# Reordering VectorE's steps in the edge pass of a two-layer graph attention kernel

## The chip, the cores and the metric
The kernel runs on one core of a Trainium2 chip. The metric is the device time of one launch in microseconds: the median of several runs. Engines are TensorE (PE), VectorE (DVE), ScalarE (ACT), GpSimd (POOL) and the DMA queues, of which SyncE (SP) and GpSimd issue most.

## The reference
Node features `x` (20000 x 512) go through a layer norm, two GATv2 attention layers over 10,000 edges and 20,000 self loops, a residual, a second layer norm and a small feed-forward part with merged weights. The part that matters here is one attention layer:

```python
def _gatv2(x, src, dst, Wl, bl, Wr, br, att, bias):
    xl = (x @ Wl + bl).reshape(N, H, C)
    xr = (x @ Wr + br).reshape(N, H, C)
    e = jax.nn.leaky_relu(xl[src] + xr[dst], NEG_SLOPE)
    logits = jnp.einsum('ehc,hc->eh', e, att)
    m = jax.ops.segment_max(logits, dst, num_segments=N)
    p = jnp.exp(logits - m[dst])
    s = jax.ops.segment_sum(p, dst, num_segments=N)
    alpha = p / s[dst]
    out = jax.ops.segment_sum(xl[src] * alpha[..., None], dst, num_segments=N)
    return out.reshape(N, H * C) + bias
```

`src` and `dst` are the edges with one self loop per node appended; H = 4 heads, C = 128.

## The kernel before
The program is a sequence of stages: a transform of all node tiles for layer 0 (which also orders the edges by destination), the edge pass of layer 0, the transform for layer 1, the edge pass of layer 1, and the feed-forward part. The change lies in the edge pass, `edge_pass(nc, layer, g)`, which runs twice.

An edge pass handles the sorted edges in T = 80 tiles of 128 rows, in groups of G = 5 tiles. Each engine has its own program, written as `pipeline(n, steps)`: for k going up, each step of the list is run, in the order of the list, for tile k + lead. So the list's order and the leads are the engine's program order, and semaphores tie the engines together. For tile t:

- GpSimd, `gather(t)`: two indirect DMAs bring the destination's rows `nv` (L642, 4 KB per row: features and transformed features) and the source's row `vs` (L644), into rings of R = 13.
- TensorE, `transposes(t)`: four 128x128 transposes of the features (L880); ScalarE copies them to SBUF (L676); `roots(t)`: eight matmul instructions with `wr` (L888) and one with the bias (L891) into `psR`.
- VectorE, `pair_sums(t)`: `psR` + `vs` (L746) and `psR` + `nv` (L747) into `z`, a ring of ZR = 3; one operand of each lies in PSUM.
- VectorE, `leaky(t)`: one scalar_tensor_tensor over 128x1024 of `z` (L752), max(0.2 z, z).
- VectorE, `product(t)`: the first half of `z` times `att` (L757); GpSimd, `product_own(t)`: the second half times `att` (L655), which waits for `leaky(t)`. Both read two operands from SBUF.
- VectorE, `logits(t)`: a reduce over `z` (L763), which waits for both products.
- Once per group: VectorE's `peaks` (L774 to L790), the running maxima; ScalarE's exponential (L683); VectorE's `sums_up` (L799 to L805). The small instructions in them each wait for the one before.
- ScalarE, `weigh(t)`: eight activations (L691, L694) into `w1`, `w2`; GpSimd, `add_own(t)`: an accumulating DMA adds `w2` to `w1` (L650); VectorE, `accumulate(t)`: the running sum `acc` (L815, a scalar_tensor_tensor over 512; on the first tile of a group four of 128, L820; L812 for tile 0), which waits for that DMA.
- ScalarE, `scale(t)` (L704), and SyncE's store (L625).

GpSimd's order per turn is product_own(k + 1), add_own(k - 6), gather(k + 7), so a product that comes late, or a gather that takes long, moves all that follows.

Of the kernel before, what the change touches and what calls it, by code (L numbers as in the profile page):

```python
# [28 lines left out]
G = 5  # L29
# [16 lines left out]
def pipeline(n, steps):  # L46

    for k in range(-max(a for _, a in steps), n):
        for step, ahead in steps:
            if 0 <= k + ahead < n:  # L50
                step(k + ahead)


def need(eng, sem, value):

    if value > 0:
        eng.wait_ge(sem, value)
# [498 lines left out]
def edge_pass(nc, layer, g):  # L556
# [3 lines left out]
    T, w = g["T"], g["w"]  # L560
# [12 lines left out]
    with ExitStack() as c:  # L573
# [148 lines left out]
        def _(dve):  # L722
            linked = 0

            def link(ins):
                nonlocal linked
                linked += 1
                ins.then_inc(s["chain"], 1)
                dve.wait_ge(s["chain"], linked)
# [11 lines left out]
            def pair_sums(t):  # L741
                u, b = t % R, t % ZR
                dve.wait_ge(got[u], got0[u] + 32 * (t // R + 1))
                dve.wait_ge(s["root"], t + 1)
                need(dve, s["logit"], t - ZR + 1)
                dve.tensor_tensor(z[:, b, 0, :], psR[t % 2][:, :], vs[:, u, :], ALU.add)  # L746
                dve.tensor_tensor(z[:, b, 1, :], psR[t % 2][:, :], nv[:, u, 1, :], ALU.add).then_inc(s["z"], 1)  # L747

            def leaky(t):
                b = t % ZR  # L750
                dve.wait_ge(s["z"], t + 1)
                dve.scalar_tensor_tensor(z[:, b, :, :], z[:, b, :, :], SLOPE, z[:, b, :, :], ALU.mult, ALU.max).then_inc(s["leaky"], 1)  # L752

            def product(t):
                b = t % ZR
                dve.wait_ge(s["leaky"], t + 1)
                dve.tensor_tensor(z[:, b, 0, :], z[:, b, 0, :], att[:, :], ALU.mult).then_inc(s["product"], 1)  # L757

            def logits(t):
                b, i = t % ZR, t // G  # L760
                dve.wait_ge(s["product"], t + 1)
                dve.wait_ge(s["product_own"], t + 1)
                dve.tensor_reduce(lg[:, i % 2, :, :, t % G], z[:, b, :, :].rearrange("p a (h c) -> p a h c", h=H), AX.X,  # L763
                                  ALU.add).then_inc(s["logit"], 1)

            def peaks(t):
                i, last = divmod(t, G)
                if last != G - 1:
                    return
                b, at = i % 2, i * G  # L770
                l, m, e = lg[:, b, :, :, :], peak[:, b, :, :], ex[:, b, :]
                factor = e[:, 2 * H * G:]
                dve.wait_ge(s["logit"], t + 1)
                link(dve.tensor_tensor(l[:, 1, :, :], l[:, 1, :, :], start_gap[:, at:at + G].unsqueeze(1).to_broadcast([P, H, G]),  # L774
                                       ALU.add))
                link(dve.tensor_tensor(m, l[:, 0, :, :], l[:, 1, :, :], ALU.max))
                if i:
                    link(dve.scalar_tensor_tensor(m[:, :, 0], top[:, i - 1, :, G - 1], gap[:, at:at + 1], m[:, :, 0],
                                                  ALU.add, ALU.max))
                link(dve.tensor_tensor_scan(flat(m), flat(gap4[:, i, :, :]), flat(m), -BIG, ALU.add, ALU.max))  # L780
                link(dve.tensor_tensor_scan(flat(top[:, i, :, :])[:, ::-1], flat(gap4_back[:, i, :, :])[:, ::-1], flat(m)[:, ::-1],
                                            -BIG, ALU.add, ALU.max))
                need(dve, s["weighted"], t - 2 * G + 1)
                dve.tensor_tensor(e[:, 0:2 * H * G].rearrange("p (a n) -> p a n", a=2), l.rearrange("p a h g -> p a (h g)"),
                                  flat(top[:, i, :, :]).unsqueeze(1).to_broadcast([P, 2, H * G]), ALU.subtract)
                if i:
                    dve.scalar_tensor_tensor(factor, top[:, i - 1, :, G - 1], gap[:, at:at + 1], top[:, i, :, 0],
                                             ALU.add, ALU.subtract).then_inc(s["bottom"], 1)
                else:
                    dve.memset(factor, -BIG).then_inc(s["bottom"], 1)  # L790

            def sums_up(t):
                i, last = divmod(t, G)
                if last != G - 1:
                    return
                b = i % 2
                e, q = ex[:, b, :], part[:, b, :, :]
                dve.wait_ge(s["exps"], i + 1)
                link(dve.tensor_tensor(flat(q), e[:, 0:H * G], e[:, H * G:2 * H * G], ALU.add))  # L799
                if i:  # L800
                    link(dve.tensor_tensor(carry[:, :], total[:, i - 1, :, G - 1], e[:, 2 * H * G:], ALU.mult))
                    link(dve.tensor_tensor(q[:, :, 0], q[:, :, 0], carry[:, :], ALU.add))
                link(dve.tensor_tensor_scan(flat(total[:, i, :, :]), flat(same4[:, i, :, :]), flat(q), 0.0, ALU.mult, ALU.add))
                need(dve, s["scaled"], t - 2 * G + 1)
                dve.reciprocal(inv[:, b, :, :], total[:, i, :, :]).then_inc(s["inverted"], 1)  # L805

            def accumulate(t):
# [9 lines left out]
                else:  # L817
                    dve.wait_ge(s["summed"], t)
                    for h in range(H):
# [2 lines left out]
                                                        ALU.mult, ALU.add)  # L822
                    last.then_inc(s["summed"], 1)

            lag = G + 2
            pipeline(T + lag, [(lambda t: leaky(t) if t < T else None, 2),
                               (lambda t: logits(t) if t < T else None, 1),
                               (lambda t: pair_sums(t) if t < T else None, 3),
                               (lambda t: product(t) if t < T else None, 2),
                               (lambda t: peaks(t) if t < T else None, 1),  # L830
                               (lambda t: sums_up(t - 1) if 1 <= t <= T else None, 1),
                               (lambda t: accumulate(t - lag) if t >= lag else None, 0)])

            dve.wait_ge(s["w_high"], 1)
# [38 lines left out]
        @block.tensor  # L873
        def _(pe):
            def transposes(t):
                u = t % R
                pe.wait_ge(got[u], got0[u] + 32 * (t // R + 1))
                need(pe, s["featT"], t - 1)
                for cc in range(KC):
                    last = pe.transpose(psT[t % 2][:, cc * P:(cc + 1) * P], nv[:, u, 0, cc * P:(cc + 1) * P], ident[:, :])  # L880
                last.then_inc(s["transposed"], 1)

            def roots(t):
                b = t % 2
                pe.wait_ge(s["featT"], t + 1)
                need(pe, s["z"], t - 1)
                for cc in range(KC):
                    pe.matmul(psR[b][:, :], nT[:, b, cc, :], wr[:, cc, :], start=(cc == 0), stop=False)  # L888
                if t == 0:
                    pe.wait_ge(s["ready"], 1)  # L890
                pe.matmul(psR[b][:, :], bias_ones[:, :], root_bias[:, :], start=False, stop=True).then_inc(s["root"], 1)  # L891

            pipeline(T, [(transposes, 6), (roots, 4)])
            pe.wait_ge(s["share_exps"], 2)
            for h in range(H):
                last = pe.transpose(psW[:, h * P:(h + 1) * P], share[:, h, :], ident[:, :])
            last.then_inc(s["share_T"], 1)
            pe.wait_ge(s["share_copied"], 1)
            pe.wait_ge(s["summed"], T)
            for h in range(H):  # L900
                last = pe.matmul(psA[:, h * C:(h + 1) * C], share_T[:, h, :], acc[:, (T - 1) % AR, h * C:(h + 1) * C],
                                 start=True, stop=True)
            last.then_inc(s["shared"], 1)


def flat(ap):
    return ap.rearrange("p h g -> p (h g)")
# [621 lines left out]
```

## Time and profile before

| what | value |
|---|---|
| median of 3 runs | 3031.74 us (3031.11 to 3032.36) |
| profiled execution, its own time | 3031.11 us |
| its span in the profile | 3029.4 us |
| VectorE busy over the span | 2517.6 us (83%) |
| TensorE busy | 2627.9 us (87%) |
| GpSimd busy | 1318.7 us (44%) |
| granted TensorE clock, mean | 0.936 |

The two edge passes lie at about 540 to 1050 us and 1585 to 2095 us of the span. The rest is outside the change. The kernel's time is the span and about 1.7 us around it. "Busy" of an engine counts an instruction from its start to its end, so a wait inside an instruction is in it.

### The profile page before, as it was taken

What the parts mean: (1) busy time and instruction counts of PE and PEld (TensorE: products, weight loads), DVE (VectorE), ACT (ScalarE), POOL (GpSimd) and SP (SyncE); (2) the same over time, 40 slices, a digit from 0 to 9 for tenths busy, and PEclk for the clock granted to TensorE, in tenths of its full rate; (3) what the DMA queues carried; (4) which work ended last, traced back from release to release, by engine and by line L of the source; (5) the groups of instructions that cost most, each with busy time, mean ns of one, the idle gap of its engine ahead of it and who ended that gap; (6) DMA issues with size and microseconds to landing.
All of it is one profiled execution on the core that took longest, in us unless ns stands there. A gap on an engine that the chain in (4) does not pass through costs nothing. (4 is left out here: it accounts for less than half of the span.)

```text
span 3029.4 us, 41062 instructions
## 1 busy us (share of the span) xinstructions
PE 2627.9 (87%) x11205; PEld 1800.7 (59%) x11205; DVE 2517.6 (83%) x5677; ACT 1696.8 (56%) x4291; POOL 1318.7 (44%) x1218
## 2 busy tenths in 40 slices
PE   6999999788888089999988888861899999969997
PEld 5777777333333078888864333320688888846665
DVE  7989998699999466677757999994988888469997
ACT  3545555277777433333323777774778877525554
POOL 0012220688887133333327888862333333014443
PEclk8999999899999599999999999985899999989998
DMA  8989999588887488888756888875999999469999
GB/s 321 341 305 320 319 324 339 185 233 240 236 240 209 116 274 276 268 269 264 263 200 205 235 240 239 241 188 169 386 357 354 348 345 346 148 176 252 249 252 158
DMA packets 332704, 789.73 MB, mean 261 GB/s; under 512 B 55118, under 2 KB 55664, under 8 KB 322266
## 3 DMA queue, kind: packets, MB, share of 16 engines
q1 hardware_dynamic: 220440, 540.20, 51.1%
q0 software_dynamic: 109584, 243.11, 33.4%
q10 hardware_dynamic: 2452, 3.79, 0.4%
q8 instruction: 93, 1.52, 0.2%
q14 instruction: 135, 1.11, 0.1%
HBM read 469.66 MB, written 329.28 MB: 264 GB/s over the span
## 5 line engine op out<-in xcount | busy, mean ns | idle before, releaser
L888 PE MATMUL bank<-wr,nT_e 128*128 128x512 f32 x1280 | 607.0, 619 | 0.5 <-DVE z_e L747 0.5
L1045 PE MATMUL bank<-whi,t_hi 128*128 128x512 f32 x1256 | 524.9, 418 | 23.9 <-DVE t_lo L406 23.9
L1047 PE MATMUL bank<-whi,t_lo 128*128 128x512 f32 x1256 | 499.3, 398 | 0.0
L1046 PE MATMUL bank<-wlo,t_hi 128*128 128x512 f32 x1256 | 498.9, 397 | 0.0
L888 PEld LDWEIGHTS bank<-wr,nT_e 128*128 128x128 f32 x1280 | 243.2, 200 | 250.5 <-issue 250.5
L912 POOL DMA_INDIRECT vin<-touched,node_slot x157 | 172.7, 1100 | 336.2 <-DMA vin<-rows 328.8
L912 POOL DMA_INDIRECT g_vin<-touched,node_slot x157 | 174.6, 1112 | 327.1 <-DMA g_xin<-in_x 303.7
L642 POOL DMA_INDIRECT nv_e<-rows,dst_row x160 | 209.9, 1312 | 175.5 <-POOLq L81 129.8
L1045 PEld LDWEIGHTS bank<-whi,t_hi 128*128 128x128 f32 x1256 | 237.9, 189 | 74.0 <-issue 17.4
L984 ACT CAST t_hi<-bank 128x512 fp32r<-128x512 f32 (+1 forms) x157 | 91.8, 585 | 329.7 <-PE bank L1047 329.6
L1047 PEld LDWEIGHTS bank<-whi,t_lo 128*128 128x128 f32 x1256 | 237.9, 189 | 58.8
L1046 PEld LDWEIGHTS bank<-wlo,t_hi 128*128 128x128 f32 x1256 | 238.5, 190 | 45.0
L1404 POOL DMA_DIRECT2D out<-f_y x157 | 135.8, 869 | 293.6 <-DVE f_y L1440 293.6
L1237 PE MATMUL bank<-g_hi,whi 128*128 128x512 f32 (+1 forms) x640 | 263.0, 411 | 0.0
L1239 PE MATMUL bank<-g_lo,whi 128*128 128x512 f32 (+1 forms) x640 | 251.7, 393 | 0.0
L1238 PE MATMUL bank<-g_hi,wlo 128*128 128x512 f32 (+1 forms) x640 | 251.0, 392 | 0.0
L655 POOL TENSOR_TENSOR z_e<-z_e,v_att 128x512 f32<-128x512 f32 x160 | 206.4, 1290 | 70.8 <-DVE z_e L752 70.4
L1013 DVE TENSOR_TENSOR t_lo<-bank,t_hi 128x512 fp32r<-128x512 f32 (+1 forms) x157 | 108.2, 689 | 154.4 <-PE bank L1047 154.4
L880 PE MATMUL bank<-ident,nv_e 128*128 128x128 f32 x640 | 111.7, 300 | 138.4 <-DMA vs_e<-rows,src_row 138.0
L296 POOL DMA_INDIRECT ordered<-pair,place x79 | 76.6, 969 | 352.4 <-DVE place L458 352.4
L691 ACT ACTIVATE w_e<-vs_e,ex_e 128x128 f32<-128x128 f32 x640 | 204.3, 391 | 34.0 <-DVE acc_e L815 18.1
L676 ACT COPY nT_e<-bank 128x512 f32<-128x512 f32 x160 | 93.6, 585 | 229.7 <-PE bank L891 180.2
(245 smaller groups left out, 6293.1 us busy)
## 6 DMA issues: line engine op xcount, KB each, us to landing
rows<-t_row SPq DMA_DIRECT2D x312, 512.0 KB, 4.4
w_e<-w_e POOLq DMA_DIRECT2D x160, 256.0 KB
touched<-done_e SPq DMA_DIRECT2D x160, 256.0 KB
xin<-in_x SPq DMA_DIRECT2D x156, 256.0 KB, 4.7
xTin<-in_xT SPq DMA_DIRECT2D x156, 256.0 KB
vin<-rows SPq DMA_DIRECT2D x156, 256.0 KB, 4.0
g_vin<-rows SPq DMA_DIRECT2D x156, 256.0 KB
g_xin<-in_x SPq DMA_DIRECT2D x156, 256.0 KB
```

What stands on the lines that cost most here:

```text
L642: pool.indirect_dma_start(nv[:, u, :, :].rearrange("p a d -> p (a d)"), None, whole, bass.IndirectOffsetOnAxis(g["dst_row"][:, t:t + 1].bi ...
L655: pool.tensor_tensor(z[:, b, 1, :], z[:, b, 1, :], att[:, :], ALU.mult).then_inc(s["product_own"], 1)
L691: act.activation(w1[:, b, h * C:(h + 1) * C], vs[:, u, h * C:(h + 1) * C], ACT.Copy, scale=probs[:, 0, h, t % G:t % G + 1])
L888: pe.matmul(psR[b][:, :], nT[:, b, cc, :], wr[:, cc, :], start=(cc == 0), stop=False)
L912: pool.indirect_dma_start(to, None, g["touched"][layer][:, :], bass.IndirectOffsetOnAxis(g["node_slot"][0:r, t:t + 1].bitcast(U32), 0), bo ...
L1045: pe.matmul(ps, hi[:, cc, :], whi[:, cc, :], start=(cc == 0), stop=False)
L1046: pe.matmul(ps, hi[:, cc, :], wlo[:, cc, :], start=False, stop=False)
L1047: last = pe.matmul(ps, lo[:, cc, :], whi[:, cc, :], start=False, stop=(cc == KC - 1))
L1237: pe.matmul(psG[cc][:, 0:n], whi[:, k, cols], hi[:, b, k, 0:n], start=(k == 0), stop=False)
L1238: pe.matmul(psG[cc][:, 0:n], wlo[:, k, cols], hi[:, b, k, 0:n], start=False, stop=False)
L1239: last = pe.matmul(psG[cc][:, 0:n], whi[:, k, cols], lo[:, b, k, 0:n], start=False, stop=(k == KC - 1))
L1404: pool.dma_start(out[t * P:t * P + r, :], y[0:r, u, :], accum_op=ALU.add).then_inc(added[u], 16)
```

## The change
VectorE's list in the edge pass gets another order and other leads, its lag goes from G + 2 to G + 3, and TensorE's two leads each go down by one.

```diff
-            lag = G + 2
-            pipeline(T + lag, [(lambda t: leaky(t) if t < T else None, 2),
-                               (lambda t: logits(t) if t < T else None, 1),
-                               (lambda t: pair_sums(t) if t < T else None, 3),
-                               (lambda t: product(t) if t < T else None, 2),
-                               (lambda t: peaks(t) if t < T else None, 1),
-                               (lambda t: sums_up(t - 1) if 1 <= t <= T else None, 1),
+            lag = G + 3
+            pipeline(T + lag, [(lambda t: pair_sums(t) if t < T else None, 2),
+                               (lambda t: product(t) if t < T else None, 1),
+                               (lambda t: leaky(t) if t < T else None, 2),
+                               (lambda t: logits(t) if t < T else None, 0),
+                               (lambda t: peaks(t) if t < T else None, 0),
+                               (lambda t: sums_up(t - 1) if 1 <= t <= T else None, 0),
                                (lambda t: accumulate(t - lag) if t >= lag else None, 0)])
...
-            pipeline(T, [(transposes, 6), (roots, 4)])
+            pipeline(T, [(transposes, 5), (roots, 3)])
```

## Rows read from the trace of the kernel before

**Rows 1.** Windows: stretch, its length, busy per engine (count), clock, DMA share, GB/s.
```profile
592.00:986.00 394.00, 334.86 (x923) 148.71 (x921) 389.12 (x639) 296.64 (x938) 330.30 (x279) 0.97 0.85 229
```

**Rows 2.** Groups of the whole span: count | busy us, mean ns | idle before.
```profile
L757 DVE TENSOR_TENSOR z_e<-z_e,v_att 128x512 f32<-128x512 f32 x160 | 144.8, 905 | 0.0
```

**Rows 3.** Timeline of VectorE, first pass: start us, duration us, instruction.
```profile
698.24 1.22 DVE L752 SCALAR_TENSOR_TENSOR z_e<-z_e 128x1024 f32<-128x1024 f32 x1
...
702.29 0.17 DVE L799 TENSOR_TENSOR part_e<-ex_e 128x20 f32<-128x20 f32 x1
...
703.32 0.67 DVE L815 SCALAR_TENSOR_TENSOR acc_e<-acc_e,same,w_e 128x512 f32<-128x512 f32 x1
703.91 1.22 DVE L752 SCALAR_TENSOR_TENSOR z_e<-z_e 128x1024 f32<-128x1024 f32 x1
...
708.63 1.22 DVE L752 SCALAR_TENSOR_TENSOR z_e<-z_e 128x1024 f32<-128x1024 f32 x1
709.77 1.21 DVE L763 TENSOR_REDUCE lg_e<-z_e 128x8 f32<-128x1024 f32 x1
710.90 0.68 DVE L746 TENSOR_TENSOR z_e<-bank,vs_e 128x512 f32<-128x512 f32 x1
...
712.09 0.68 DVE L757 TENSOR_TENSOR z_e<-z_e,v_att 128x512 f32<-128x512 f32 x1
712.69 0.74 DVE L815 SCALAR_TENSOR_TENSOR acc_e<-acc_e,same,w_e 128x512 f32<-128x512 f32 x1
713.35 1.21 DVE L752 SCALAR_TENSOR_TENSOR z_e<-z_e 128x1024 f32<-128x1024 f32 x1
...
716.81 1.79 DVE L757 TENSOR_TENSOR z_e<-z_e,v_att 128x512 f32<-128x512 f32 x1
718.52 1.12 DVE L820 SCALAR_TENSOR_TENSOR acc_e<-acc_e,ex_e,w_e 128x128 f32<-128x128 f32 x4
...
723.63 0.17 DVE L774 TENSOR_TENSOR lg_e<-lg_e,start_gap 128x20 f32<-128x20 f32 x1
...
725.03 0.74 DVE L815 SCALAR_TENSOR_TENSOR acc_e<-acc_e,same,w_e 128x512 f32<-128x512 f32 x1
725.69 1.22 DVE L752 SCALAR_TENSOR_TENSOR z_e<-z_e 128x1024 f32<-128x1024 f32 x1
...
727.96 0.68 DVE L746 TENSOR_TENSOR z_e<-bank,vs_e 128x512 f32<-128x512 f32 x1
```

**Rows 4.** Timeline of GpSimd, the same stretch.
```profile
703.58 1.26 POOL L644 DMA_INDIRECT vs_e<-rows,src_row  x1 [0.30 <-issue]
705.21 1.27 POOL L655 TENSOR_TENSOR z_e<-z_e,v_att 128x512 f32<-128x512 f32 x1 [0.37 <-DVE z_e L752]
...
709.25 1.44 POOL L644 DMA_INDIRECT vs_e<-rows,src_row  x1 [0.30 <-issue]
710.70 1.31 POOL L655 TENSOR_TENSOR z_e<-z_e,v_att 128x512 f32<-128x512 f32 x1
...
713.24 2.23 POOL L642 DMA_INDIRECT nv_e<-rows,dst_row  x1 [0.30 <-issue]
715.77 0.97 POOL L644 DMA_INDIRECT vs_e<-rows,src_row  x1 [0.30 <-issue]
716.75 1.29 POOL L655 TENSOR_TENSOR z_e<-z_e,v_att 128x512 f32<-128x512 f32 x1
...
719.27 1.03 POOL L642 DMA_INDIRECT nv_e<-rows,dst_row  x1 [0.30 <-issue]
```

**Rows 5.** Timeline of TensorE, the same stretch.
```profile
720.67 1.11 PE L880 MATMUL bank<-ident,nv_e 128*128 128x128 f32 x4 [2.22 <-DMA vs_e<-rows,src_row]
721.58 4.72 PE L888 MATMUL bank<-wr,nT_e 128*128 128x512 f32 x8
726.23 0.49 PE L891 MATMUL bank<-root_bias_e,bias_ones 33*128 33x512 f32 x1
...
727.14 3.60 PE L888 MATMUL bank<-wr,nT_e 128*128 128x512 f32 x8
```

## The prediction

> **What bounds the kernel now.** The change touches only the two edge passes, so I first cut the trace to one of them. The table of windows [rows 1] is for the stretch of the first pass in which pair sums and accumulation both run. VectorE is busy 389.1 of 394.0 us, TensorE 334.9, GpSimd 330.3, ScalarE 296.6. VectorE's program order is the schedule: whatever makes one of its instructions longer makes the pass longer.
>
> The list of groups then shows that "busy" hides waiting [rows 2]. L757 multiplies 128x512 elements; a clean one, at 712.09, takes 0.68 us [rows 3], yet the mean of 160 is 0.905. The excess is 160 x 0.225 = 36.0 us. The timeline shows where it sits: L757 at 716.81 takes 1.79 us, and beside it GpSimd's product L655 runs from 716.75 to 718.04 [rows 3, 4]. Both read two operands from SBUF. L757 ends 0.56 us after L655 does. Its delay is 1.79 - 0.68 = 1.11, which is (end of the product - start of L757) - 0.12. The excess is thus 36.0 / 1.11 = 32.4 such stalls, about one per group of five tiles.
>
> The third view is GpSimd's own order: product, add issue L650, gather L642, gather L644, product. Why is the product late once a group? The gathers stretch: L642 at 713.24 takes 2.23 us, L644 0.97 to 1.44 [rows 4]. Set beside VectorE they end at fixed distances: 715.47 is 0.91 after the end of L752 (714.56), 710.69 is 0.84 after the end of the L752 of 708.63 (709.85), 704.84 is 0.85 after the end of the L815 of 703.32 (703.99). So a gather needs something about 0.12 us after its start that a VectorE instruction with two SBUF operands holds to its end; undisturbed it takes 0.97 (L644) or 1.03 (L642, at 719.27). The reduce L763 and the pair sums L746/L747 (one operand from a PSUM bank) hold nothing: products run beside them at normal length.
>
> The Trainium skill says the first half of this (SBUF — State Buffer, "Who interferes with whom"): a VectorE instruction with two SBUF inputs contends with a GpSimd instruction that reads SBUF, and the one that starts first blocks the other fully. The 1.79 us row agrees.
>
> **A check of the method on the order before.** VectorE's starts give the costs of a turn [rows 3]: two pair sums 1.19 (710.90 to 712.09), L757 0.60, leaky 1.14 (708.63 to 709.77), reduce 1.13, add 0.66 (712.69 to 713.35): 4.72. Once per group come 1.40 for the peaks (723.63 to 725.03), 1.03 for the sums (702.29 to 703.32) less 0.07 since the add behind them takes 0.59, 0.39 for the four-part add (1.05 for 0.66: the 1.12 of 718.52 less the 0.07 by which the next instruction starts early), and one stall of 1.11. Sum 23.60 + 1.40 + 0.96 + 0.39 + 1.11 = 27.46; measured from leaky to leaky, 698.24 to 725.69: 27.45.
>
> **The change, part by part.** *TensorE's (5, 3) for (6, 4):* only the difference of the two leads orders its queue, and that stays 2. The instruction stream is the same one: 0 us.
>
> *Lag and leads on VectorE:* renumbered by one, the order before is sums(3) L757(2) peaks(1) add(-7) leaky(3) reduce(2); after it is sums(3) L757(2) leaky(3) reduce(1) peaks(1) add(-7). No instruction is added or removed. Leaky moves ahead of the add, the reduce comes one tile later and ahead of the peaks. The add keeps its distance to the peaks and to GpSimd's and ScalarE's tiles.
>
> What moves is who stands beside the product. It starts 0.08 after leaky's end (705.13, 705.21) and runs about 1.29. Before, it lay over the reduce and the pair sums, which it doesn't hurt, and had until L757 to finish. After, it lies over the reduce, and right behind the reduce comes a two-operand instruction in every turn: the add, the peaks' first or the sums' first.
>
> I lay out one group, clock at zero at each turn's first pair sum. L757 runs 1.19 to 1.87, leaky 1.79 to 3.01, reduce from 2.93, next instruction at 4.06. GpSimd [rows 4]: product at 3.09 if it is free, L642 2.54 after the product's start (710.70 to 713.24, the add's issue lies between), 0.30 between gathers, product 0.01 after L644.
> - Sums turn: product 3.09 to 4.38, stall 4.38 - 4.06 - 0.12 = 0.20; turn 4.06 + 0.20 + 1.03 + 0.59 = 5.88. L642 at 5.63 meets the add (to 5.96), ends 6.86; L644 at 1.28 of the next turn meets L757 (to 1.87), ends 2.72: product on time.
> - First plain turn: stall 0.20, turn 4.92. L642 falls at 0.71 of the next turn, free, ends 1.74; L644 at 2.04 meets leaky, which now stands there, and ends 3.01 + 0.85 = 3.86. Product 3.87 to 5.16.
> - Second plain turn: stall 5.16 - 4.06 - 0.12 = 0.98, turn 5.70. GpSimd hangs on the same product's end, so L642 is again at 0.71 and the next product at 3.87.
> - Four-part turn: stall 0.98, turn 4.06 + 0.98 + 1.05 = 6.09. L642 at 0.32, L644 at 1.65; it asks at 1.77, 0.02 before leaky starts. If it wins, it ends 1.87 + 0.85 = 2.72, product on time.
> - Peaks turn: the peaks now wait for the reduce just issued, about 0.10 (estimate: its tail of 0.08 and a little for the semaphore). Stall 0.10, turn 4.16 + 0.10 + 1.40 + 0.66 = 6.32.
>
> Sum 28.91, against 27.45: +1.46 a group. Turns with both leaky and add are 70 per pass (k from 8 to 77), 14 groups, 28 in all: +40.9 us. Outside them: the 32.4 - 28 = 4.4 stalls of the lead-in go (-4.9); one reduce per pass is no longer done in the start's idle time while TensorE is behind (+2 x 1.13 = +2.3); getting into and out of the pattern costs some three late products of 1.0 (estimate, +3). Sum +41.3.
>
> Bounds. That a scalar_tensor_tensor (L815, L820) is stalled by the product is in no row. Upper bound: like L757, 0.98 when late. Lower bound: nothing. I take the upper: L752 and L815 hold the gathers off exactly as L757's kind does, so they use the same thing. With nothing, the group is 26.75 to 27.72 (rival B).
>
> What may be late next is TensorE. The slowest tile of a group has its last matmul end at 726.72 and its pair sum start at 727.96 [rows 3, 5]. In the new order the gather's issue ends at 3.86 of a turn and the pair sums that hang on it start three turns after that turn's start: 5.88 + 4.92 + 5.70 = 16.5, so 12.6 us remain. Landing 3.93 (716.74 to 720.67), transposes and matmuls 6.05 (to 726.72): 10.0. It fits, and a longer turn leaves more. GpSimd's product has a whole turn more until its reduce, the accumulating DMA some 4 us more until its add. No new wait there.
>
> **Rivals.**
> - *A, the close race lost:* leaky beats L644 in the four-part turn, the peaks turn meets a late product: 0.88 for 0.10, group 29.69, 28 x 0.78 = 21.8 more: 3095. For it: L642 at 713.24 lost such a race by 0.01; against: L644 at 703.58 got in ahead of an L752 0.33 after it. 0.02 is less than my layout can tell.
> - *B, the other side, faster:* only two-operand tensor_tensor instructions (L757, peaks, sums) wait for the product, L815 and L820 don't. Then the plain turns are 4.72, the four-part one 5.11, and with products on time for the peaks 4.72 + 4.72 + 5.11 + 6.32 + 5.88 = 26.75, -0.70 a group, -19.6, -2.6 outside: 3009. If products drift late the peaks turn has 0.97 more and B ends at 3036. It decides below a stall of 0.26 a turn on average for the adds of the three turns that have nothing ahead of them: 3 x 0.26 is what 27.45 has over 26.75, with the 2.6 outside shared out over 28.
> - *C, no gather is held up in the new places:* every product is on time, stalls of 0.20: 4.92 + 4.92 + 5.31 + 6.32 + 5.88 = 27.35, -2.8 - 2.6: 3026. Against it stand the three gathers above. The same section of the Trainium skill would have it so: it infers that a tensor_tensor doesn't slow descriptor generation. The 2.23 and 1.44 us rows speak against that here.
> - *D, TensorE's clock:* it idles 2.22 us ahead of one tile a group, and the eight matmuls then take 4.72 for 3.60, part of them at 1.2 GHz [rows 5]; over the stretch it was granted 0.97 of the full clock [rows 1]. With turns of 5.8 it idles more. A tile wholly at half the clock would take twice the 3.60, and with its transposes some 4.5 us more than at full clock; one such per group would outrun the 2.6 us to spare by about 2: 28 x 2 = 56 more, 3128.
> - *The change doesn't do what it says:* true for the TensorE part, 0 us.
>
> **How the numbers follow.** Forecast 45%, A 28%, B 8% (5 faster, 3 not), C 4%, D 6%, and 9% for other patterns of late products, mostly slower and between 3040 and 3110. The profiled execution took 3031.1; + 41.3 = 3072.4, and the median of the runs is 0.6 above it: 3073. From 3040 to 3100 lie the forecast, A and half the rest, about 8 in 10; B, C, D are left out. The forecast's own range is 3060 to 3085. Less than 0.2%, 6 us, can't be told from no change. Faster 0.07, same 0.05, slower 0.88.
>
> **What will show it.** L757 back to 0.68 in all turns; L815 and L820's first part at 1.7 in the turns after the first plain one and at 0.9 in the others; L774 or L799 lengthened a little; L644 at about 1.8 in two turns of five; leaky to leaky over five turns 28.9. I am wrong if L815 stays at 0.74 beside a running L655 (B), if products start right at leaky's end in every turn (C), or if pair sums wait for TensorE (D).

## The result, and the profile after

The changed kernel takes 3087.25 us (median of 4 runs, 3083.90 to 3088.62) against 3032.05 for the kernel before beside it: 55.2 us or 1.8% slower, ratio 1.0177 with a 95% interval of 1.0165 to 1.0190. The forecast was 3073 in a range of 3040 to 3100, rival A was 3095. The time fell in the range, which had been made wide enough for rival A, and between the two; it is 2 us outside the forecast's own range of 3060 to 3085. The pattern in the trace is rival A's.

The program order of TensorE is the same in both kernels, instruction by instruction. The whole difference is VectorE's order and what follows from it. The windows table of the first pass, for the stretch in which pair sums and accumulation both run (it is 415 us long now, 394 before) [rows 1]; columns as there:

```profile
592.00:1007.00 415.00, 344.90 (x927) 151.30 (x927) 409.51 (x637) 289.08 (x922) 338.81 (x279) 0.96 0.83 216
```

VectorE is again busy nearly all the time (409.5 of 415.0), TensorE's busy time went up by 10 us and its clock is 0.96 for 0.97. (The two stretches are not equally long.) Rival D, TensorE becoming the bound, did not come: VectorE's waits of over 0.1 us ahead of a pair sum all lie in the first 46 us of a pass. What grew is the length of VectorE's own instructions. Groups of the whole span, after (count | busy us, mean ns | idle before):

```profile
L815 DVE SCALAR_TENSOR_TENSOR acc_e<-acc_e,same,w_e 128x512 f32<-128x512 f32 x128 | 120.2, 939 | 24.7 <-DMA w_e<-w_e 24.0
...
L757 DVE TENSOR_TENSOR z_e<-z_e,v_att 128x512 f32<-128x512 f32 x160 | 112.3, 702 | 0.0
...
L820 DVE SCALAR_TENSOR_TENSOR acc_e<-acc_e,ex_e,w_e 128x128 f32<-128x128 f32 x120 | 56.1, 525 | 5.3 <-DMA w_e<-w_e 5.3
...
L774 DVE TENSOR_TENSOR lg_e<-lg_e,start_gap 128x20 f32<-128x20 f32 x32 | 26.4, 826 | 1.1
...
L799 DVE TENSOR_TENSOR part_e<-ex_e 128x20 f32<-128x20 f32 x32 | 11.6, 362 | 2.5 <-ACT ex_e L683 2.5
```

and the three of before that were not needed until now:

```profile
L815 DVE SCALAR_TENSOR_TENSOR acc_e<-acc_e,same,w_e 128x512 f32<-128x512 f32 x128 | 92.9, 726 | 24.5 <-DMA w_e<-w_e 24.0
...
L820 DVE SCALAR_TENSOR_TENSOR acc_e<-acc_e,ex_e,w_e 128x128 f32<-128x128 f32 x120 | 33.8, 339 | 5.4 <-DMA w_e<-w_e 5.4
...
L774 DVE TENSOR_TENSOR lg_e<-lg_e,start_gap 128x20 f32<-128x20 f32 x32 | 5.3, 166 | 0.1
```

L757 is down from a mean of 905 ns [rows 2] to 702: its stalls are nearly gone, 32.5 us. In their place the adds L815 and L820 took 27.3 and 22.3 us more, the peaks' first instruction L774 21.1 us, and the sums' first, L799, has a mean of 362 ns where a clean one takes 170 [rows 3]. The wait moved from one instruction to four: 27.3 + 22.3 + 21.1 + 6.1 - 32.5 = 44.3 of the 55.5 us between the two spans.

VectorE's timeline over one group of five tiles, after, columns as in [rows 3]:

```profile
703.51 1.21 DVE L752 SCALAR_TENSOR_TENSOR z_e<-z_e 128x1024 f32<-128x1024 f32 x1
...
705.89 1.03 DVE L774 TENSOR_TENSOR lg_e<-lg_e,start_gap 128x20 f32<-128x20 f32 x1
...
712.87 0.34 DVE L799 TENSOR_TENSOR part_e<-ex_e 128x20 f32<-128x20 f32 x1
...
716.45 1.22 DVE L752 SCALAR_TENSOR_TENSOR z_e<-z_e 128x1024 f32<-128x1024 f32 x1
...
718.71 0.86 DVE L815 SCALAR_TENSOR_TENSOR acc_e<-acc_e,same,w_e 128x512 f32<-128x512 f32 x1
...
721.29 1.21 DVE L752 SCALAR_TENSOR_TENSOR z_e<-z_e 128x1024 f32<-128x1024 f32 x1
...
723.56 1.65 DVE L815 SCALAR_TENSOR_TENSOR acc_e<-acc_e,same,w_e 128x512 f32<-128x512 f32 x1
...
729.19 2.05 DVE L820 SCALAR_TENSOR_TENSOR acc_e<-acc_e,ex_e,w_e 128x128 f32<-128x128 f32 x4
...
732.96 1.21 DVE L752 SCALAR_TENSOR_TENSOR z_e<-z_e 128x1024 f32<-128x1024 f32 x1
```

and GpSimd's beside it, to be read against [rows 4]:

```profile
703.41 2.17 POOL L644 DMA_INDIRECT vs_e<-rows,src_row  x1 [0.30 <-issue]
705.56 1.31 POOL L655 TENSOR_TENSOR z_e<-z_e,v_att 128x512 f32<-128x512 f32 x1
...
711.91 1.27 POOL L655 TENSOR_TENSOR z_e<-z_e,v_att 128x512 f32<-128x512 f32 x1 [1.50 <-DVE z_e L752]
...
715.94 1.45 POOL L644 DMA_INDIRECT vs_e<-rows,src_row  x1 [0.30 <-issue]
717.76 1.27 POOL L655 TENSOR_TENSOR z_e<-z_e,v_att 128x512 f32<-128x512 f32 x1 [0.37 <-DVE z_e L752]
...
721.57 1.78 POOL L644 DMA_INDIRECT vs_e<-rows,src_row  x1 [0.30 <-issue]
723.36 1.29 POOL L655 TENSOR_TENSOR z_e<-z_e,v_att 128x512 f32<-128x512 f32 x1
```

Leaky to leaky over the five tiles is 732.96 - 703.51 = 29.45 us, against 27.45 before. Each turn can be read in turn:

- Plain turn with a product in time: L655 runs 717.76 to 719.03, L815 starts at 718.71 and takes 0.86 for 0.74.
- Plain turn with a late product: L644 starts at 721.57, leaky ends at 722.50, L644 ends 0.85 later and lets L655 go at 723.36, 0.20 us ahead of L815 at 723.56, which then takes 1.65. This is the late product of the layout, to some hundredths.
- Four-part turn: the same, L820's four parts take 2.05 for 1.12.
- Peaks turn: L644 starts at 703.41, leaky at 703.51. The gather does not get in: it takes 2.17 us and ends 0.86 after leaky's end (704.72). L655 starts at 705.56, and L774 takes 1.03 us for 0.17. The gather needs its turn 0.12 us after its start, at 703.53, and leaky is 0.02 ahead of that; the forecast had the gather in front by 0.02 us.
- Sums turn: product in time (711.91), L799 takes 0.34.

### The profile page after: what moved, and what is told of

The parts are those of the page before. It is cut to its first block and busy times, and to the rows that moved or that the text cites. A ratio compares the mean times of both kernels' runs of the same rounds, so it can differ in the third digit from the quotient of the medians.

```text
span 3084.9 us, 41062 instructions
## 1 busy us (share of the span) xinstructions
PE 2641.7 (86%) x11205; PEld 1800.3 (58%) x11205; DVE 2566.0 (83%) x5677; ACT 1689.2 (55%) x4291; POOL 1329.8 (43%) x1218
## 5 line engine op out<-in xcount | busy, mean ns | idle before, releaser
L888 PE MATMUL bank<-wr,nT_e 128*128 128x512 f32 x1280 | 614.3, 625 | 30.4 <-DVE z_e L747 29.9
L912 POOL DMA_INDIRECT vin<-touched,node_slot x157 | 165.8, 1056 | 342.4 <-DMA vin<-rows 334.4
L644 POOL DMA_INDIRECT vs_e<-rows,src_row x160 | 244.0, 1525 | 48.8 <-issue 48.8
L655 POOL TENSOR_TENSOR z_e<-z_e,v_att 128x512 f32<-128x512 f32 x160 | 205.5, 1284 | 100.5 <-DVE z_e L752 100.1
L642 POOL DMA_INDIRECT nv_e<-rows,dst_row x160 | 172.7, 1080 | 175.6 <-POOLq L81 129.9
```

Of the source, the lines that this page charges most:

```text
L642: pool.indirect_dma_start(nv[:, u, :, :].rearrange("p a d -> p (a d)"), None, whole, bass.IndirectOffsetOnAxis(g["dst_row"][:, t:t + 1].bi ...
L644: pool.indirect_dma_start(vs[:, u, :], None, halves, bass.IndirectOffsetOnAxis(g["src_row"][:, t:t + 1].bitcast(U32), 0)).then_inc(got[u], 16)
L655: pool.tensor_tensor(z[:, b, 1, :], z[:, b, 1, :], att[:, :], ALU.mult).then_inc(s["product_own"], 1)
L912: pool.indirect_dma_start(to, None, g["touched"][layer][:, :], bass.IndirectOffsetOnAxis(g["node_slot"][0:r, t:t + 1].bitcast(U32), 0), bo ...
```

## The experiments

Each run was timed beside the kernel before, on the same chip as it; the runs used three chips, and the median of the kernel before was 3033.1 to 3034.5 us on them. Ratios compare a run with the kernel before beside it. Measured ratios carry their 95% intervals.

**1 and 2. The product taken away.** GpSimd's product is cut to one column, in the order before and in the changed one. These two kernels leave out the multiplication of nearly all of the second half of `z` by `att`.

```diff
-                pool.tensor_tensor(z[:, b, 1, :], z[:, b, 1, :], att[:, :], ALU.mult)
+                pool.tensor_tensor(z[:, b, 1, 0:1], z[:, b, 1, 0:1], att[:, 0:1], ALU.mult)
```

> The order before, with GpSimd's product L655 cut to one column of 512 (so seven eighths... nearly all of the second half of z is left without att: that part of the computation is left out). Theory (the product stalls VectorE): no L757 of 1.8 us is left, 32 stalls of 1.11 us go, 3032 - 36 = 2996 us, five tiles take 26.35 us. Rival (VectorE's long L757 has another cause, such as the gathers): still a long L757 once a group, 3025 or more.

> The changed order, with the same cut of L655 to one column. Theory (all of the loss is stalls behind the product): L815, L820 and L774 back at 0.75, 1.12 and 0.17 us, five tiles at 26.45 us, 2.8 + 2.3 us above the order before with the same cut: about 3001 us. Rival 1 (the loss lies in the order itself: the peaks waiting for their reduce, the deferred reduce, TensorE or the gathers): the 55 us between the two orders stay, about 3050. Rival 2 (half of each): 3025.

Measured: 2997.4 us (ratio 0.9882, 0.9866 to 0.9899) and 3006.0 us (0.9909, 0.9893 to 0.9926). So 37 us of stalls go from the order before (36 expected) and 81 us from the changed one; of the 55 us between the two orders 8.6 are left, where 5 were expected. Groups of the changed order without the product:

```profile
L644 POOL DMA_INDIRECT vs_e<-rows,src_row x160 | 253.6, 1585 | 48.8 <-issue 48.8
...
L757 DVE TENSOR_TENSOR z_e<-z_e,v_att 128x512 f32<-128x512 f32 x160 | 108.7, 679 | 0.0
...
L815 DVE SCALAR_TENSOR_TENSOR acc_e<-acc_e,same,w_e 128x512 f32<-128x512 f32 x128 | 92.7, 724 | 24.6 <-DMA w_e<-w_e 24.0
...
L655 POOL TENSOR_TENSOR z_e<-z_e,v_att 128x1 f32<-128x1 f32 x160 | 33.0, 206 | 176.8 <-DVE z_e L752 176.3 <-issue 0.4
...
L774 DVE TENSOR_TENSOR lg_e<-lg_e,start_gap 128x20 f32<-128x20 f32 x32 | 5.8, 180 | 1.1
```

L815, L757 and L774 are at their clean lengths. And the gather L644 is as slow as ever, a mean of 1585 ns: it still waits for VectorE's two-operand instructions, but that costs nothing once no product stands behind it. The gathers hurt only through the product that they make late. The 8.6 us left are the order's own price: five tiles take 26.49 us here for 26.38 (pair sum to pair sum), from the first to the last pair sum the two passes take 4.1 us more, and from the last pair sum to the last accumulation the two passes take 3.7 us more (34.94 and 33.97 for 33.09 and 32.11). The peaks' wait for their reduce is in the first of these, and the deferred reduce most likely in the second; no run separates them.

**3. The race, given to the gather.** The changed kernel with one more instruction, a memset on a tile that is not used until the end of the pass, ahead of leaky in the peaks turn alone.

```diff
             def leaky(t):
                 b = t % ZR
                 dve.wait_ge(s["z"], t + 1)
+                if t % G == 1:
+                    dve.memset(share[:, 0, :], 0.0)
```

> The changed kernel with one short VectorE memset (128 columns of an unused tile, about 0.1 to 0.2 us) ahead of leaky in one turn of five, the peaks turn. Theory (rival A of the prediction: in that turn leaky beats the gather L644 to the reading port by some hundredths): the gather now gets in first, L644 goes from 2.17 to about 1.1 us, L774 from 1.03 to about 0.25, the turn from 7.1 to 6.4, so 28 x (0.77 - 0.15) = 17 us less: 3070 us although an instruction was added. Rival (the late product has another cause): the memset costs its own time, 3089 to 3092.

Measured: 3071.7 us (1.0128, 1.0113 to 1.0144), about 15 us faster than without the added instruction (3087.25 there; 0.49% by the two ratios). VectorE and GpSimd in that turn (L753 is the memset; lines behind it are numbered 2 higher):

```profile
815.62 0.68 DVE L759 TENSOR_TENSOR z_e<-z_e,v_att 128x512 f32<-128x512 f32 x1
816.27 0.17 DVE L753 MEMSET share_e<- 128x128 f32 x1
816.36 1.16 DVE L754 SCALAR_TENSOR_TENSOR z_e<-z_e 128x1024 f32<-128x1024 f32 x1
...
818.68 0.23 DVE L776 TENSOR_TENSOR lg_e<-lg_e,start_gap 128x20 f32<-128x20 f32 x1
```

```profile
816.12 1.03 POOL L644 DMA_INDIRECT vs_e<-rows,src_row  x1 [0.30 <-issue]
817.60 1.27 POOL L655 TENSOR_TENSOR z_e<-z_e,v_att 128x512 f32<-128x512 f32 x1 [0.45 <-DVE z_e L754]
```

L644 takes 1.03 for 2.17, the product is in time, L776 (the L774 of before) takes 0.23 for 1.03, and the group falls from 29.46 to 28.75 us. The forecast's own group was 28.91, without a memset; this one is shorter, memset included, since every turn came out some hundredths shorter than laid out. The late product of the peaks turn does come from that one hand-over.

**4. A third order, add ahead of the reduce.**

```diff
                                (lambda t: leaky(t) if t < T else None, 2),
+                               (lambda t: accumulate(t - lag) if t >= lag else None, 0),
                                (lambda t: logits(t) if t < T else None, 0),
                                (lambda t: peaks(t) if t < T else None, 0),
-                               (lambda t: sums_up(t - 1) if 1 <= t <= T else None, 0),
-                               (lambda t: accumulate(t - lag) if t >= lag else None, 0)])
+                               (lambda t: sums_up(t - 1) if 1 <= t <= T else None, 0)])
```

> A third order: the changed one with the add moved from behind the reduce, peaks and sums to ahead of the reduce. Theory: the add already holds the shared reading port when leaky ends, so the product waits for it and then lies over reduce and pair sums; L815 stays at 0.75 in every turn. Late products meet L757, and in the peaks and sums turns the peaks or sums. By the layout about 28.1 us for five tiles (27.7 to 28.6), between the two orders: 3047 us (3035 to 3065). Rival (what costs is that the peaks stand right behind their reduce, and leaky early): as the changed kernel, 3087.

Measured: 3074.4 us (1.0138, 1.0121 to 1.0155), outside the stated 3035 to 3065; five tiles take 29.02 us for the 28.1 expected. Half of the theory held: L815 stays at 0.74 to 0.75 in every turn, and the product is the one that waits for it. The four-part turn is where the estimate failed:

```profile
811.56 1.22 DVE L752 SCALAR_TENSOR_TENSOR z_e<-z_e 128x1024 f32<-128x1024 f32 x1
812.70 2.90 DVE L820 SCALAR_TENSOR_TENSOR acc_e<-acc_e,ex_e,w_e 128x128 f32<-128x128 f32 x4
815.53 1.21 DVE L763 TENSOR_REDUCE lg_e<-z_e 128x8 f32<-128x1024 f32 x1
```

```profile
812.85 1.03 POOL L644 DMA_INDIRECT vs_e<-rows,src_row  x1 [0.31 <-issue]
813.89 1.29 POOL L655 TENSOR_TENSOR z_e<-z_e,v_att 128x512 f32<-128x512 f32 x1
```

The four parts take 2.90 us together for the 1.12 of [rows 3], and that turn is 7.1 us long. Read one by one they take 0.34, 0.34, 2.12 and 0.34 us, so all of the loss lies in the third:

```profile
813.22 2.12 DVE L820 SCALAR_TENSOR_TENSOR acc_e<-acc_e,ex_e,w_e 128x128 f32<-128x128 f32 x1
```

The gather ends 0.85 us after the first part (813.04), so it got its turn between two parts, and the product follows it at once. The third part starts 0.67 us before the product does and yet ends 0.16 us after the product's end (815.18): it was held although it stands first in the record. This is so in 24 of the 30 groups of the two passes. The stated theory had no such wait.

**5. One part of the change alone: leaky early, the reduce left at its place.**

```diff
-            pipeline(T + lag, [(lambda t: leaky(t) if t < T else None, 2),
-                               (lambda t: logits(t) if t < T else None, 1),
-                               (lambda t: pair_sums(t) if t < T else None, 3),
+            pipeline(T + lag, [(lambda t: pair_sums(t) if t < T else None, 3),
                                (lambda t: product(t) if t < T else None, 2),
+                               (lambda t: leaky(t) if t < T else None, 3),
                                (lambda t: peaks(t) if t < T else None, 1),
                                (lambda t: sums_up(t - 1) if 1 <= t <= T else None, 1),
-                               (lambda t: accumulate(t - lag) if t >= lag else None, 0)])
+                               (lambda t: accumulate(t - lag) if t >= lag else None, 0),
+                               (lambda t: logits(t) if t < T else None, 2)])
```

> One part of the change alone: leaky moved ahead of peaks, sums and add, the reduce left where it was (two tiles ahead, last in the turn). Theory: in the plain turns the add holds the product off and nothing is lost, but in the peaks, sums and four-part turns the product gets in between two short instructions and stalls the next for up to 1.25 us: about 29.7 us for five tiles, 3090 us (3075 to 3105). Rival (the late reduce is what costs): as before or faster, 3032 or less.

Measured: 3069.6 us (1.0120, 1.0104 to 1.0137), outside the stated 3075 to 3105; five tiles take 28.57 us. The sign is the theory's: leaky early alone costs 35 us, so a loss needs no late reduce. (That the late reduce has only a small price of its own is shown by the runs without the product, not by this one.) The size was 20 us less than expected, since the stall expected in the peaks turn did not occur (6.19 us), and only the sums turn (7.36) carries one of over a microsecond:

```profile
706.13 1.89 DVE L803 TENSOR_TENSOR_SCAN total_e<-same,part_e 128x20 f32<-128x20 f32 x1
```

```profile
705.67 0.97 POOL L644 DMA_INDIRECT vs_e<-rows,src_row  x1 [0.30 <-issue]
706.65 1.30 POOL L655 TENSOR_TENSOR z_e<-z_e,v_att 128x512 f32<-128x512 f32 x1
```

It is the pattern of the four-part turn of run 4: L803, 0.20 us long when clean, starts 0.52 us ahead of a product that follows a gather at once, and ends only after it.

**6 and 7. GpSimd's order.** VectorE's order as before; the add's issue between the two gathers, or behind both.

```diff
             pipeline(T + G + 1, [(lambda t: product_own(t) if t < T else None, 1),
-                                 (lambda t: add_own(t - G - 1) if t > G else None, 0),
-                                 (lambda t: gather(t) if t < T else None, 7)])
+                                 (lambda t: gather(t) if t < T else None, 7),
+                                 (lambda t: add_own(t - G - 1) if t > G else None, 0)])
```

(For the run with the add between, `gather` is split into its two DMAs and the add's step stands between them.)

> The order before on VectorE; on GpSimd the add's issue L650 stands between the two gathers of a turn instead of ahead of them. Theory: the first gather's read then falls into the pair sums, which hold nothing, so GpSimd is late less often or by less: stalls of L757 of about 0.3 instead of 1.1 us, 26.8 us for five tiles, 3013 us (3000 to 3025). Rival (GpSimd is late because its own work fills the turn): no change within 0.3%, 3032.

> The order before on VectorE; on GpSimd the add's issue stands behind both gathers. Theory: the first gather's read falls into the pair sums, the second meets the add: a smaller gain than with the add between, 27.2 us for five tiles, 3025 us (3010 to 3040). Rival: no change, 3032.

Measured: 3024.1 us (0.9969, 0.9957 to 0.9981) and 3015.3 us (0.9935, 0.9921 to 0.9949). Both are faster than before, but the ranking came out the other way: the stall with the add between is 0.36 us in two turns of five, 27.07 us for five tiles. With the add behind both, the groups fall into two kinds, 26.45 and 28.0 us, and the kind changes within one pass. The trace shows the branch in one turn:

```profile
1717.16 2.62 POOL L644 DMA_INDIRECT vs_e<-rows,src_row  x1 [0.30 <-issue]
...
1745.18 1.47 POOL L644 DMA_INDIRECT vs_e<-rows,src_row  x1 [0.30 <-issue]
```

The same gather L644 in the same turn of two groups: at 1717.16, 1.89 us after the turn's first pair sum (1715.27), it takes 2.62 us, to 0.84 after the end of leaky; at 1745.18, 1.92 after the pair sum of 1743.26, it takes 1.47, to 0.85 after the end of the add ahead of leaky. The product behind the first is issued late, and stalls follow in the next two turns.

**8 and 9. A gap for the hand-over.** The memset of run 3, now in the order before, ahead of leaky in the turn in which L642 takes 2.23 us [rows 4]; and the same in the run with the add behind both gathers.

```diff
             def leaky(t):
                 b = t % ZR
                 dve.wait_ge(s["z"], t + 1)
+                if t % G == 4:
+                    dve.memset(share[:, 0, :], 0.0)
```

> The order before, with the same short memset (165 ns by the run race_won, 0.14 us on VectorE's path) ahead of leaky in the turn of each group in which the gather L642 takes 2.23 us. Theory (the gather is passed over when leaky follows the add without a gap, and gets in when a gap is left): L642 ends at the add's end, the next product is in time, no L757 of 1.8 us in the steady groups; 27.46 + 0.14 - 1.11 = 26.5 us for five tiles, 28 x 0.97 = 27 us less, 3007 us (3002 to 3014). Rival (the gather's wait has another cause, and GpSimd is late by its own work): the 28 memsets add 4 us, 3038.

> The run gather_gather_add (GpSimd issues both gathers and then the add) with the same memset. Theory: its groups of 28.0 us come from the gather L644 passed over between add and leaky in that same turn, so they all fall to about 26.6; 26.6 against 27.46 in 28 groups, 24 less: 3010 us (3004 to 3016), and the runs spread less. Rival (the two patterns have another cause): as before with 4 us more, 3019.

Measured: 3008.7 us (0.9921, 0.9907 to 0.9934) and 3001.2 us (0.9898, 0.9883 to 0.9913). The first lies in its stated range; the second is 3 us below its own (3004 to 3016), and its executions spread by 6.7 us, hardly less than the 7.4 without the memset, where less had been expected. One instruction of 165 ns in 32 turns takes 24.5 us off the kernel before. GpSimd in run 8, the turn with the gap, and VectorE beside it (L753 is the memset):

```profile
791.63 1.10 POOL L642 DMA_INDIRECT nv_e<-rows,dst_row  x1 [0.30 <-issue]
...
794.02 1.31 POOL L655 TENSOR_TENSOR z_e<-z_e,v_att 128x512 f32<-128x512 f32 x1
```

```profile
791.09 0.74 DVE L817 SCALAR_TENSOR_TENSOR acc_e<-acc_e,same,w_e 128x512 f32<-128x512 f32 x1
791.80 0.17 DVE L753 MEMSET share_e<- 128x128 f32 x1
791.89 1.16 DVE L754 SCALAR_TENSOR_TENSOR z_e<-z_e 128x1024 f32<-128x1024 f32 x1
...
795.29 0.68 DVE L759 TENSOR_TENSOR z_e<-z_e,v_att 128x512 f32<-128x512 f32 x1
```

L642 ends at 792.73, 0.90 after the add's end (791.83) instead of after leaky's. The product runs 794.02 to 795.33, and L757 (L759 here), from 795.29, is clean: 0.68 us. The memset does two things at once: it makes leaky start later, so that L642 starts 0.25 us ahead of it where it was 0.11, and it leaves a gap. Run 8 doesn't separate them. In run 9 the gathers that had been passed over already started 0.54 to 0.57 us ahead of leaky, and there the order of the starts can't have been what failed. The groups of the two runs take 26.42 and 26.5 us. The last is the best version found, 1.0% under the kernel before; it has a mean L757 of 701 ns.

## Why the prediction came out as it did

- *What bounds the pass, and that its excess is stalls behind the product:* shown. Without the product the kernel before loses 37 us, 36.0 had been read off L757's mean.
- *TensorE's leads are no change:* shown, its program is the same.
- *A scalar_tensor_tensor waits for the product as L757 does:* shown, and rival B with it refuted. In size the stall is (end of the product - start) - 0.2, not - 0.12: 0.12 us in time (0.20 in the layout), 0.91 when late (0.98). This term was 0.07 to 0.08 a turn too large. Where the prediction lists what will show it, it puts L820's first part at 1.7 us in such a turn; by its own stall of 0.98 on a part of 0.34 it should read 1.3, and 1.26 is measured.
- *Gathers make the product late in the turns after the first plain one:* shown. The turns were laid out at 5.88, 4.92, 5.70, 6.09 and, by rival A, 7.10; they measure 5.85, 4.85, 5.64, 6.03 and 7.10. Rival C, with no gather held up, is refuted.
- *The step that failed is the four-part turn's race,* "If it wins, it ends 1.87 + 0.85 = 2.72, product on time". L644 starts at 1.69 of the turn, not 1.65, and leaky goes first. By the layout's own arithmetic the oversized stall is what turned it: with 0.91 for 0.98 the four-part turn is 6.03 us instead of 6.09, GpSimd's gathers, which hang on the product of that turn, fall that much later into the next (L642 at 0.36, not 0.32), and L644 needs its turn at 1.81 where leaky starts at 1.80. Run 3 shows that this one hand-over is what divides 28.9 from 29.5. The prediction called it too close to tell and gave the losing side 28 in 100, yet the number that it stands on, 3073, is that of the winning side. That the time lies in the stated range is owed to the range, which took in both outcomes.
- *Outside the groups:* rival A's 28 x 2.24 was too much by some 6 us, because the five turns came out 0.23 us shorter than laid out (29.46 for 29.69). The last group of each pass is shorter still (27.84 and 27.85 us), since the gathers stop seven tiles before the end; the layout counted it in full. From the first to the last pair sum the two passes grew by 25.3 and 26.5 us; 3.7 of the 55.5 us between the spans lie outside them. From the last pair sum to the last accumulation the passes take 35.06 and 34.08 us for 33.26 and 32.28, 3.6 more in all; the rest cancels out. The prediction had 2.3 for the deferred reduce there and an estimated 3 for getting in and out of the pattern.
- *Rival D, TensorE late:* not seen, as above.

The rule of the Trainium skill that a two-operand VectorE instruction and a GpSimd instruction that reads SBUF block each other fully (SBUF — State Buffer, "Who interferes with whom") is borne out for scalar_tensor_tensor too (L815 at 1.65 us for 0.74). The same section has the one that starts first go first. That held where L815 started ahead of the product in run 4 and kept its 0.74 to 0.75 us. By the starts in the record it did not hold for a waiting gather, nor for an instruction that starts just ahead of a product that follows a gather (both below), and the runs decide.

## What to carry to other kernels

When an engine is busy 99% of the time, compare the mean of each of its instructions with its shortest: stalls inside instructions are busy time. If GpSimd reads SBUF beside VectorE, write down for one period which VectorE instructions have two SBUF operands and where GpSimd's instruction falls, its DMA issues too; an order that looks neutral can put that instruction ahead of every one of them. And where two engines in a tight rhythm meet within hundredths of a microsecond, don't trust the layout's winner: leave a gap on purpose, as here, where 0.14 us in one turn of five saved 24.5 us in all.

## What the runs showed of the hardware that was not expected

A gather that is waiting for VectorE's two-operand instruction isn't sure of its turn when the next such instruction follows without a gap. In the run without the product, in the changed order, L644 starts ahead of leaky by 0.5 us and is still passed over:

```profile
786.69 2.58 POOL L644 DMA_INDIRECT vs_e<-rows,src_row  x1 [0.30 <-issue]
```

```profile
786.60 0.68 DVE L757 TENSOR_TENSOR z_e<-z_e,v_att 128x512 f32<-128x512 f32 x1
787.20 1.22 DVE L752 SCALAR_TENSOR_TENSOR z_e<-z_e 128x1024 f32<-128x1024 f32 x1
```

It ends at 789.27, 0.85 after leaky's end (788.42), not after L757's (787.28), though in the changed kernel the gather at 715.94, 0.51 ahead of its leaky, got in (1.45 us). Over that whole run 48 of the 53 gathers that waited for L757 with leaky right behind it were passed over; in the changed kernel it was 1 of 38. In the run with the add behind both gathers the gather that started 0.57 us ahead of leaky was passed over and the one 0.54 ahead was not. With a memset of 165 ns between the two instructions the waiting gather got in each time: 80 times of 80 in the profiles of the three kernels with it. What exactly decides without a gap is open.

The second surprise is who waits when a product follows a gather at once. The third part of L820 in run 4 (24 turns) and L803 in run 5 (24 turns) start 0.65 to 0.69 and 0.52 to 0.54 us before the product's start in the record, and still end with the product: 2.12 us for 0.34 and 1.89 for 0.20. A layout that lets the instruction with the earlier start go first misses these waits. Why the VectorE instruction is already held before the gather has ended, no run here shows.
